# Expert products taken whole inside a step, with new places for them in two recurrences

### What is the reference?

```python
def step(carry, xz_t):                       # layers 0 and 3 (LSTM)
    prev_h, prev_c = carry
    z = xz_t + prev_h @ Wh
    ai, af, ao, ag = jnp.split(z, 4, axis=1)
    next_c = sigmoid(af) * prev_c + sigmoid(ai) * tanh(ag)
    next_h = sigmoid(ao) * tanh(next_c)
...
next_h = jnp.tanh(xp_t + prev_h @ Wh)        # layer 1
...
for e in range(E):                           # layer 2
    h = gelu(context_c @ ew1[e] + eb1[e])
    out = out + w_be[:, e] * mask[e] * (h @ ew2[e] + eb2[e])
shared = gelu(context_c @ sw1 + sb1) @ sw2 + sb2
```

### What does the change do?

An expert product whose two halves lie in the same step is issued as one product of 256 columns; a half left alone by the end of a step is issued as before. To make halves neighbours, the order within an item has the half innermost. The rooms, counted in halves, become 6 a step up to step 63 and 5 after that in the first recurrence (before: 5 and 6 in turn), 8 a step in the second (7 and 8 in turn). The middle has three places (8, 12, 7) instead of two (9, 12); the third one is step 0 of the second recurrence. The second `up` item is begun two steps later than it could be. The products of x2 start at place 20 of a block instead of 18. Four f32 products whose results nothing reads are put in at the start and one where the tanh recurrence starts; at the start, the transposes come behind one more `first_h_product`.

```diff
-PRODUCTS_SLOT_3 = 18
+PRODUCTS_SLOT_3 = 20
-ROOMS_FIRST = (5, 6)
-ROOMS_SECOND = (7, 8)
+ROOM_FIRST = 5
+ROOM_SECOND = 8
 ROOM_LAST = 4
-MIDDLE_ROOMS = (9, 12)
+MIDDLE_ROOMS = (8, 12, 7)
...
-    SECOND = T + len(MIDDLE_ROOMS)
+    SECOND = T + len(MIDDLE_ROOMS) - 1
...
     def room(u):
-        if DRAIN <= u < SECOND:
+        if DRAIN <= u <= SECOND:
             return MIDDLE_ROOMS[u - DRAIN]
         if u == T - 1:
             return ROOM_LAST
-        if u in (0, SECOND):
-            return 0
-        return max((ROOMS_FIRST[u % 2] if u < SECOND else ROOMS_SECOND[(u - SECOND) % 2]) - other_products(u), 0)
+        return max((ROOM_FIRST + (u < 2 * BLOCK) if u < SECOND else ROOM_SECOND) - other_products(u), 0) if u > 0 else 0
...
+        if kind == "up" and q == 1 and n % MM_PER_ITEM == 0:
+            unit += 2
...
             def expert_products(u):
-                for n in products_in[u]:
+                here = products_in[u]
+                for n in here:
                     kind, q = items[n // MM_PER_ITEM]
-                    r = n % MM_PER_ITEM
+                    r, half = divmod(n % MM_PER_ITEM, 2)
+                    whole = n - half in here and n - half + 1 in here
+                    if whole and half == 1:
+                        continue
+                    at, size = half * P, TOK if whole else P
...
-                        last = mm(tb(up_ps[:, first:first + P]),
+                        last = mm(tb(up_ps[:, j * TOK + at:j * TOK + at + size]),
                                   up_w[:, e, k, (GROUP * g + j) * P:(GROUP * g + j + 1) * P],
-                                  x1[:, t:t + HALF_BLOCK, k, :], k == 0, k == 1)
+                                  x1[:, t:t + size // B, k, :], k == 0 and half == 0, k == 1)
...
-                        last = mm(down_ps[:, first:first + P], down_w[:, e, GROUP * g + j, m * P:(m + 1) * P],
-                                  hid[:, q % 4, j * TOK + half * P:j * TOK + (half + 1) * P], g == 0 and r == 0,
+                        last = mm(down_ps[:, m * TOK + at:m * TOK + at + size],
+                                  down_w[:, e, GROUP * g + j, m * P:(m + 1) * P],
+                                  hid[:, q % 4, j * TOK + at:j * TOK + at + size], g == 0 and first,
...
+            def keep_warm():
+                mm(bulk0[:, 0:TOK], ones[:], wh[:, 0, 0:TOK], True, True)
...
             first_h_product(0)
+            keep_warm()
             first_h_product(1)
+            keep_warm()
+            first_h_product(2)
+            max_row(0)
             transposes(0, up_ps)
-            max_row(0)
-            first_h_product(2)
             first_h_product(3)
...
+            pe.wait_ge(xT_ready, 2 * HALVES)
+            for n in range(2):
+                mm(up_ps[:, 0:TOK], ones[:], wh[:, 0, 0:TOK], True, True)
             pe.wait_ge(wh_split, 1)
...
                     if r[2] == 0:
+                        mm(up_ps[:, 0:TOK], ones[:], wh[:, 0, 0:TOK], True, True)
                         pe.wait_ge(w1_split, 1)
```

More of the change, by code:

```diff
@@ L761, in expert_products @@
             def expert_products(u):
-                for n in products_in[u]:
+                here = products_in[u]
+                for n in here:
                     kind, q = items[n // MM_PER_ITEM]
-                    r = n % MM_PER_ITEM
+                    r, half = divmod(n % MM_PER_ITEM, 2)
[3 more added lines that the diff above has]
+                    at, size = half * P, TOK if whole else P
+                    first, last_part = r == 0 and half == 0, r == MM_PER_ITEM // 2 - 1 and (whole or half == 1)
                     run, g = divmod(q, GPE)
@@ L767, in expert_products @@
                     if kind == "up":
-                        if r == 0:
+                        if first:
                             if g == 0 and e == ACTIVE[c][0]:
@@ L775, in expert_products @@
                                 pe.wait_ge(hid_ready, q)
-                        j, half, k = r // (2 * HALVES), r // HALVES % 2, r % HALVES
-                        first, t = j * TOK + half * P, c * BLOCK + half * HALF_BLOCK
-                        last = mm(tb(up_ps[:, first:first + P]),
+                        j, k = divmod(r, HALVES)
+                        t = c * BLOCK + half * HALF_BLOCK
+                        last = mm(tb(up_ps[:, j * TOK + at:j * TOK + at + size]),
                                   up_w[:, e, k, (GROUP * g + j) * P:(GROUP * g + j + 1) * P],
-                                  x1[:, t:t + HALF_BLOCK, k, :], k == 0, k == 1)
-                        if r == MM_PER_ITEM - 1:
+                                  x1[:, t:t + size // B, k, :], k == 0 and half == 0, k == 1)
+                        if last_part:
                             last.then_inc(up_done, 1)
                     else:
-                        if r == 0:
+                        if first:
                             pe.wait_ge(hid_ready, q + 1)
@@ L788, in expert_products @@
                                 pe.wait_ge(y_evac, HALVES * run)
-                        m, half, j = r // (2 * GROUP), r // GROUP % 2, r % GROUP
-                        first = m * TOK + half * P
-                        last = mm(down_ps[:, first:first + P], down_w[:, e, GROUP * g + j, m * P:(m + 1) * P],
-                                  hid[:, q % 4, j * TOK + half * P:j * TOK + (half + 1) * P], g == 0 and r == 0,
+                        m, j = divmod(r, GROUP)
+                        last = mm(down_ps[:, m * TOK + at:m * TOK + at + size],
+                                  down_w[:, e, GROUP * g + j, m * P:(m + 1) * P],
+                                  hid[:, q % 4, j * TOK + at:j * TOK + at + size], g == 0 and first,
                                   g == GPE - 1 and j == GROUP - 1)
-                        if r == MM_PER_ITEM - 1 and g == GPE - 1:
+                        if last_part and g == GPE - 1:
                             last.then_inc(down_done, 1)
```

### Where does the old version spend its time?

How to read it: one execution, slowest core, us unless ns; L and a number is a source line. 1 busy time by engine, 2 the same in 40 slices (tenths; PEclk the granted TensorE clock), 3 DMA queues, 4 the chain that set the end, 5 groups by cost and what they waited for, 6 DMA issues and landing times.

```text
span 1388.8 us, 63491 instructions
## 1 busy us (share of the span) xinstructions
PE 1276.4 (92%) x25887; PEld 1214.6 (87%) x25887; DVE 1120.1 (81%) x8298; ACT 723.7 (52%) x2866; POOL 0.4 (0%) x5
## 2 busy tenths in 40 slices
PE   8999999999999999999999999999999999966443
PEld 7777789999999999999989998999999899965332
DVE  5888987888888888888968878788787878778775
ACT  3555555555555655655535554555545455453442
POOL 0000000000000000000000000000000000000000
PEclk7899999999999999999989999999999999976555
DMA  5363120010100101010110010010101011010000
GB/s 161 101 201 130 64 98 13 12 49 11 49 12 11 51 16 49 11 41 11 41 62 18 18 56 10 27 39 10 56 10 48 25 37 37 2 63 2 10 2 9
DMA packets 28624, 58.11 MB, mean 42 GB/s; under 512 B 3161, under 2 KB 12973, under 8 KB 27565
## 3 DMA queue, kind: packets, MB, share of 16 engines
q1 hardware_dynamic: 28180, 54.03, 11.6%
q10 hardware_dynamic: 152, 0.04, 0.0%
HBM read 34.67 MB, written 19.40 MB: 39 GB/s over the span
## 4 chain that ended last, share of the span: by engine, by line
PE 76%; DVE 18%; ACT 3%; issue 1%; DVEq 0%; ACTq 0%
PE z_half L647 26%; PE down L647 20%; PE up L647 19%; PE z_rnn L647 8%; PE bulk L647 3%; DVE prod L1292 3%; DVE cell L1298 2%; ACT cell L1002 2%; DVE h L1314 2%; DVE zs L1286 2%; DVE h_seq L1309 2%; DVE o_scaled L1303 2%; DVE h L1310 1%; DVE y L1368 1%; DVE rnn_zs L1342 1%
## 5 line engine op out<-in xcount | busy, mean ns | idle before, releaser
L647 PEld LDWEIGHTS z_half<-h,wh 128*128 128x128 f16 x16320 | 463.1, 97 | 135.0 <-DVE h L1314 112.7
L647 PE MATMUL z_half<-h,wh 128*128 128x16 f16 x16320 | 491.1, 170 | 89.4 <-DVE h L1314 87.0
L1002 ACT ACTIVATE cell<-zs 128x32 f32<-128x32 f32 x1020 | 215.0, 229 | 423.5 <-DVE zs L1286 423.0
L1286 DVE TENSOR_REDUCE zs<-z_half 128x32 f32<-128x64 f32 x1020 | 211.6, 223 | 151.6 <-PE z_half L647 144.8
L647 PE MATMUL up<-x,up_w 128*128 128x128 f32 x2304 | 325.7, 283 | 1.0 <-ACT hid L1057 1.0
L647 PE MATMUL down<-hid,down_w 128*128 128x128 f32 x2304 | 324.8, 282 | 0.2 <-ACT y L1047 0.2
L1029 ACT ACTIVATE tanh_c<-cell 128x8 f32<-128x8 f32 x1024 | 213.7, 209 | 168.3 <-DVE cell L1298 128.2
L647 PEld LDWEIGHTS up<-x,up_w 128*128 128x128 f32 x2304 | 287.4, 194 | 2.5 <-ACT hid L1057 1.2
L647 PEld LDWEIGHTS down<-hid,down_w 128*128 128x128 f32 x2304 | 285.4, 192 | 1.5 <-issue 0.2
L1292 DVE SCALAR_TENSOR_TENSOR prod<-cell 128x16 f32<-128x16 f32 x1024 | 175.9, 172 | 53.8 <-ACT cell L1002 9.1
L1314 DVE TENSOR_TENSOR h<-h_seq,h 128x8 f16<-128x8 f32 x1024 | 170.7, 167 | 26.7
(11 more groups left out here) (183 smaller groups left out, 721.9 us busy)
## 6 DMA issues: line engine op xcount, KB each, us to landing
expert_out<-y SPq DMA_DIRECT2D x36, 256.0 KB, 2.0
wh<-expert_out SPq DMA_DIRECT2D x28, 256.0 KB, 5.6
x_products<-y SPq DMA_DIRECT2D x12, 512.0 KB, 3.0
xz<-x_products SPq DMA_DIRECT2D x6, 1024.0 KB, 5.1
up_w<-in_L_cond_ew_dram SPq DMA_DIRECT2D x4, 1024.0 KB, 8.2
down_w<-in_L_cond_ew_dram SPq DMA_DIRECT2D x4, 1024.0 KB, 9.6
x_rows<-in_x_dram SPq DMA_DIRECT2D x16, 128.0 KB
wx<-in_L_cond_Wx_dram SPq DMA_DIRECT2D x2, 1024.0 KB, 8.2
```

Source lines behind the costliest of these rows:

```text
L647: return nc.tensor.matmul(out_ap, lhsT, rhs, start=start, stop=stop, skip_group_check=True)
L1002: nc.scalar.activation(cell[:, m, 1:1 + GATES].rearrange("p g b -> p (g b)"), zs[:, m].rearrange("p g b -> p (g b)"), ACT.Tanh, scale=gate ...
L1286: nc.vector.reduce_sum(zs[:, m], z_of(step, m).rearrange("p g a b -> p g b a"), AX_X).then_inc(zs_ready, 1)
```

### What were the times without the change?

| | |
|---|---|
| median of 3 runs | 1399.17 us (1396.65 to 1399.23) |
| profiled execution | 1390.99 us, span 1388.8 us, granted clock 0.935 |
| TensorE busy (PE) | 1276.4 us, 92% |
| VectorE busy (DVE) | 1120.1 us, 81% |
| ScalarE busy (ACT) | 723.7 us, 52% |
| chain that ended last | PE 76%, DVE 18%, ACT 3% |
| 400 to 600 us (first recurrence, with experts) | PE busy 200.00, DVE 168.68, clock 1.00 |
| 900 to 1100 us (second recurrence, with experts) | PE busy 197.38, DVE 159.83, clock 1.00 |
| 1320 to 1380 us (second recurrence, experts done) | PE busy 24.55 of 60.00, clock 0.50; a step's z products 1.02 us, idle before them 1.50 us, ended by DVE h L1314 |
| 10 to 20 us, and 30 to 40 us (start) | clock 0.50, and 0.51 |

### Faster or slower?

The edit saved 1.6% of the run time.

The changed kernel takes 1377.18 us (median of 4 executions, 1375.46 to 1377.90); the kernel before took 1399.20 us beside it (1396.65 to 1401.32). The ratio is 0.9842, 95% interval 0.9822 to 0.9861: 22.0 us less. Measured a second time, beside more executions of the kernel before (9, median 1392.20, 1386.64 to 1408.12), the changed kernel took 1376.96 us: 15.2 us less by the medians, and a ratio of 0.9911 (0.9884 to 0.9939), which is 12 us. The two profiled executions differ by 14.3 us (1390.99 and 1376.69). So the changed kernel's time is steady, and the size of the gain depends on which executions of the kernel before stand beside it; the experiments bear on why.

A forecast was written before the change was run, and what follows sets the result against it. Two limits take turns: the path of h through VectorE and ScalarE sets lighter steps, TensorE the heavier ones. The terms -16 + 2 + 9 - 7 - 4 sum to -16 us, giving 1383 us, range 1373 to 1393.

The forecast's parts named there:

- The step that put the waits at 7 us: Second recurrence: products of x2 two places later no longer meet the unfinished combine, so 7 us of waits go.
- the kept clock: Start and after the gate: unread products and third middle place keep the clock up where it fell to half, 4 us less.
- First recurrence, forecast 16 us less: From step 64 on: five halves in every step give about 2.47 us instead of 2.555, over 192 steps 16 us less.
- The early steps, forecast 2 us more: Early steps of the first recurrence: six halves instead of five and a half cost 2 us more.
- Second recurrence, forecast 9 us more: Eight halves' worth in every step: 2.62 us against a 2.57 mean, experts ending after some 190 steps, 9 us more.

### Why the prediction came out as it did

The forecast was 1383 us (1373 to 1393), 16 us less than the 1399.2 us measured before; the changed kernel took 1377.18 us. Sign and range hold, but partly by luck: the first recurrence gave half of what was forecast for it, the move of the products of x2 gave more, and the two errors partly offset each other. The 1399.2 us were also a high draw: two larger sets of executions of the kernel before have medians of 1392.3 and 1392.2 us, and against the second the gain is 15.2 us (12 us by the ratio).

**The main cause of the gain is the move of the products of x2 by two places, off a wait.** Made alone, on the kernel before, it took the median from 1392.2 to 1378.0 us, 14.2 us less (12 us by the ratio); the whole change took 1377.0 us beside it. Undone alone, it took the changed kernel from 1377.2 to 1387.9 us. At place 18 of a block TensorE waited four times, about 2.5 us each and 9.9 us in all, for VectorE to combine the experts' outputs into x2; at place 20 it waits for it not once. In the two pairs of traces that differ by this move alone, steps 16 to 255 of the second recurrence got 9.5 us shorter (621.2 to 611.7) and 11.8 us shorter (631.0 to 619.1).

What the medians show beyond the waits goes with the clock, and only part of it can be placed. The traces of the kernel before and of the one with this move alone differ by 4.3 us more ahead of the first of these waits, where TensorE's work is the same instruction for instruction: that part is chance, most of it a fall of the clock at the start. The granted clock fell at single waits in two traces: with the first recurrence's rooms alone changed, the four instructions behind such a wait took 2.07 instead of 1.13 us, and its step 6.57 instead of 5.05 us. In the trace of the kernel before it fell at none of the first three waits, and was already low at the fourth. The larger sets of executions of kernels with these products at place 18 (9 to 25 each) spread over 8 to 21 us, those with them at place 20 (4 to 10 each) over 1.5 to 6 us. The longer executions of the kernel before have the lower mean clock (1386.6 us at 0.940, 1408.1 us at 0.918), which would explain why the first comparison showed 22.0 us and the traces 14.3; which falls those executions had was not traced, so this stays likely and not shown.

**The step that put the waits at 7 us failed in size.** It counted three waits and took the stretch searched, which ended at 1240 us, for the whole; a fourth stands at about 1263 us. And it counted only the waiting, not what the clock does at it.

**All places and joins together nearly cancel.** Against the kernel with the x2 move alone, the whole change is only 1.0 us ahead (1376.96 against 1378.00); the forecast had these parts and the kept clock at 9 us less. In its parts:

- First recurrence, forecast 16 us less over the 192 steps from step 64 on: 160 of them took 399.8 us instead of 414.1, 14.3 us less, but the last 32 took 6.3 us more, which leaves 8.0 us. For the 160 steps the mechanism is right: five halves' worth leave a step at the 2.47 us of the path of h through VectorE and ScalarE. The same steps took 399.4 us with every product issued as two halves, so TensorE does not set them, and joining has no part in it.
- The early steps, forecast 2 us more for six halves: steps 1 to 63 took 0.9 us more than in the kernel with the x2 move alone (164.3 against 163.5 us).
- Second recurrence, forecast 9 us more for even, fuller steps: 2.61 to 2.62 us in the trace, as estimated (2.62), until step 191 (forecast 190). Against the kernel with only the x2 move, steps 16 to 255 took 7.4 us more (619.1 against 611.8). Without joining they took 627.3 us and the kernel 1384.4: joining is worth 7 to 8 us there, where TensorE sets the step.
- A step of the second recurrence with 8 fewer instructions over the same columns is 0.055 us shorter (2.67 - 2.615), about 7 ns an instruction. The Trainium skill, page "TensorE: Matmul & The Clock Gate", section "Wait — 56ns, not 53.3ns?", states a fixed cost of about 2.5 ns per matmul above its columns. The traces agree in kind and not in size, so the measured 7 ns stand; the weight loads, busy 197 of 200 us without joining and 177 with it, may be the reason instead, and no run separates the two.

**The step that was missing: the filled step that grew thinner let the clock fall.** For eight steps near the end of the first recurrence the room is cut by two halves for other products. Before, three and four halves in turn were left there; with five as the base it is three at most. The clock fell to half for 24 us, steps grew from about 2.6 us to between 3.2 and 3.8 us, and the 32 last steps took 91.3 instead of 85.0 us. With one more half there the clock stayed at 1.00 and the kernel took 1369.6 us, 7.5 us less.

**The 4 us credited to a kept clock at the start and after the gate were shown in part.** After the gate, the first 15 steps got 1.4 us shorter (40.5 to 39.1); from 710 to 730 us the clock was at 0.82 and 0.84 before, and at 1.00 after. At the start, the fall from 10 to 20 us stayed (0.50 before, 0.51 after). The fall from 30 to 40 us is in the trace of the kernel before and in that with the first recurrence's rooms alone changed, is not in that with only the x2 move, and is in none of the five traces of kernels that have the unread products. Where it came it cost some 2.7 us (steps 1 to 63: 166.2 against 163.5 us, both without unread products). As it can stay away without them, whether they keep it away is open. The new rooms of the middle and the later `up` item were not run by themselves.

### What carries over to other kernels?

Search every wait of a kind over the whole trace, and see what the granted clock does at each: here moving one batch of work two places later, off a wait for VectorE, was worth about as much as the whole of a change that looked like a change of product shapes. In a recurrence, fill each step up to the length that the recurrent path sets by itself; here work joined into fewer instructions paid only where TensorE ends the step. When filling is taken down, look for the steps that already were the thinnest.

### What was not expected of the hardware?

The granted clock fell to half while TensorE counted as nearly fully busy: 9.73 of 10 us busy before the fall, 10.00 of 10 during it, and no idle time of TensorE longer than 0.3 us in the steps ahead of it. It stayed low for 24 us in the changed kernel, at the same place in both of its traces. With one more 128-column half product a step it did not fall in the one trace taken, nor did it in the kernel with only the products of x2 moved, where TensorE was busy 9.80 of 10 us at the same steps (615 to 625 us). The busy share read from the profile hardly told them apart.

The Trainium skill, page "TensorE: Matmul & The Clock Gate", section "Part 1: The HAM clock gate (the "warmup" mystery)", says that the throttled state is the default and that activity releases it, with a phase that differs from run to run. The falls at single waits of 2.5 us, there in some traces and not in others, agree with it. The fall under a busy share of 10.00 of 10 us does not, if activity is read as that share; here the measurement decides.
